# Making keys and values one at a time inside the attention instead of ahead of it

### What does this kernel compute?

```python
def _atrous_attn(q, k, v, num_heads, r):
    ...
    kp = _unfold3(k, r).reshape(B, num_heads, hd, 9, H, W)
    attn = jax.nn.softmax(jnp.einsum('bnchw,bnckhw->bnkhw', qh, kp) * scale, axis=2)
    vp = _unfold3(v, r).reshape(B, num_heads, hd, 9, H, W)
    out = jnp.einsum('bnkhw,bnckhw->bnchw', attn, vp)
    ...
def _window_attn(x_bhwc, qkv_w, proj_w, proj_b, num_heads, r):
    xc = x_bhwc.transpose(0, 3, 1, 2)
    C = xc.shape[1]
    qkv = _conv1x1(xc, qkv_w)
    out = _atrous_attn(qkv[:, :C], qkv[:, C:2 * C], qkv[:, 2 * C:], num_heads, r)
    return jnp.einsum('bhwc,oc->bhwo', out, proj_w) + proj_b
...
n1 = _ln(tx, ln1_w, ln1_b)
t1 = tx + _window_attn(n1, qkv1_w, proj1_w, proj1_b, NUM_HEADS, 1)
t2 = tx + _window_attn(n1, qkv2_w, proj2_w, proj2_b, NUM_HEADS, 2)
t3 = tx + _window_attn(n1, qkv3_w, proj3_w, proj3_b, NUM_HEADS, 3)
```

### Which lines change?

`BEFORE` keeps two q tasks and the k and v of chunks 0 to 2 of dilation 1: 14 tasks. The other 20 of dilation 1 join those of dilations 2 and 3 (84 in all), sorted by a block at which they are due. Each block that has no q task and no projection takes the first one that is allowed there, so no block has more than one. Keys and values of a chunk now alternate; before, the blocks at places 2, 3, 5 and 6 of a strip held values and 5, 6 and 7 keys, and block 5 could hold a key or value task and the two projections. VectorE's low halves now stand ahead of the projection's add and of the normalisation in its loop. The number of tasks and what they compute is as before.

```diff
+FIRST_CHUNKS = 3
+MADE_AHEAD = 6
+NOT_BEFORE = 33
+PROJECT_AT = 5
 def make_tasks():
 
-    keys = [Task("k", 1, c, t) for c in range(NCH) for t in range(CT)]
-    values = [Task("v", 1, c, i) for c in range(NCH) for i in range(2)]
-    before = [Task("q", 1, 0, 0), Task("q", 1, 0, 1)] + keys[:5]
-    for i, v in enumerate(values):
-        before += [v] + keys[5 + i:6 + i]
-    by_r = {r: [st for st in STRIPS if st.r == r] for r in DILATIONS}
-    slots = {st.index: {} for st in STRIPS}
+    before = [Task("q", 1, 0, 0), Task("q", 1, 0, 1)]
+    by_block, taken = {}, set()
     for st in STRIPS:
         if st.index + 1 < len(STRIPS):
-            slots[st.index][0] = [Task("q", STRIPS[st.index + 1].r, st.index + 1, 0)]
-            slots[st.index][1] = [Task("q", STRIPS[st.index + 1].r, st.index + 1, 1)]
-    for r in (2, 3):
-        old = by_r[r - 1]
-        keys = []
+            for t in range(CT):
+                by_block[st.first + t] = [Task("q", STRIPS[st.index + 1].r, st.index + 1, t)]
+        taken |= {st.first, st.first + 1} | ({st.first + PROJECT_AT} if st.index else set())
+    waiting = []
+    for r in DILATIONS:
         for c in range(NCH):
-            last = max(st.index for st in old if rows_read(st)[0] < (c + 1) * CH_ROWS and rows_read(st)[1] >= c * CH_ROWS)
-            keys += [(last + 1, Task("k", r, c, t)) for t in range(CT)]
-        values = [Task("v", r, c, t) for c in range(NCH) for t in range(2)]
-        for st in old + by_r[r]:
-            free = [i for i in (5, 6, 7, 3, 2) if i not in slots[st.index]]
-            if values:
-                many = 2 if r == 3 or st.index > by_r[r - 1][1].index else 4
-                for i in ([i for i in (2, 3, 5, 6) if i in free])[:many]:
-                    if values:
-                        slots[st.index][i] = [values.pop(0)]
-                        free.remove(i)
-            for i in [i for i in free if i >= 5]:
-                if keys and keys[0][0] <= st.index:
-                    slots[st.index][i] = [keys.pop(0)[1]]
-        assert not keys and not values
-    by_block = {}
-    for st in STRIPS:
-        for i, todo in slots[st.index].items():
-            by_block[st.first + i] = todo
+            def reads(st):
+                return rows_read(st)[0] < (c + 1) * CH_ROWS and rows_read(st)[1] >= c * CH_ROWS
+            due = min(st.first for st in STRIPS if st.r == r and rows_read(st)[1] >= c * CH_ROWS) - MADE_AHEAD
+            free = max((st.blocks[-1].index + 1 for st in STRIPS if st.r == r - 1 and reads(st)), default=0)
+            for t in range(2):
+                k, v = Task("k", r, c, t), Task("v", r, c, t)
+                if r == 1 and c < FIRST_CHUNKS:
+                    before += [k, v]
+                else:
+                    waiting += [(due, max(free, due - NOT_BEFORE), k), (due, due - NOT_BEFORE, v)]
+    waiting.sort(key=lambda w: w[0])
+    for n in range(NB):
+        if n in taken:
+            continue
+        able = [w for w in waiting if w[1] <= n]
+        if able:
+            waiting.remove(able[0])
+            assert able[0][0] >= n
+            by_block.setdefault(n, []).append(able[0][2])
+    assert not waiting
     return before, by_block
 
 
 BEFORE, BY_BLOCK = make_tasks()
-PROJECT_AT = 5
 
 ALL = list(BEFORE)
 BEFORE_N = len(BEFORE)
@@ -1192,13 +1197,13 @@
                 for n in range(NB + 5):
                     if n < NB:
                         take_max(b, n)
+                    for task in BY_BLOCK.get(n - 1, []):
+                        low_part(b, task)
                     if n in PROJECT_BY_BLOCK:
                         for t in range(CT):
                             add(b, FIND["p", 0, PROJECT_BY_BLOCK[n], t])
                     if 0 <= n - 4 < NB:
                         normalise(b, n - 4)
-                    for task in BY_BLOCK.get(n - 1, []):
-                        low_part(b, task)
                 for t in range(CT):
                     add(b, FIND["p", 0, len(STRIPS) - 1, t])
 
```

### Where does the old version spend its time?

How to read it: one execution, slowest core, us unless ns; L and a number is a source line. 1 busy time by engine, 2 the same in 40 slices (tenths; PEclk the granted TensorE clock), 3 DMA queues, 4 the chain that set the end, 5 groups by cost and what they waited for, 6 DMA issues and landing times.

```text
span 5148.2 us, 113401 instructions
## 1 busy us (share of the span) xinstructions
PE 4226.5 (82%) x35192; PEld 2539.7 (49%) x35192; DVE 3569.5 (69%) x7339; ACT 3008.8 (58%) x5852; POOL 2767.1 (54%) x3621
## 2 busy tenths in 40 slices
PE   3979988699587998879958899877986789987897
PEld 2446666344235666533423666653432366664343
DVE  4547776599655777669955577657994567765798
ACT  0258888455235888745523688874551368886454
POOL 0027778366203777746610477774660057786565
PEclk6999999899799999989979999998997999998898
DMA  3033433000103343310011434330001143432000
GB/s 147 1 85 90 94 87 83 36 25 24 55 11 90 88 97 85 70 43 25 25 47 21 94 88 99 82 88 12 25 25 47 31 98 89 101 79 73 20 25 22
DMA packets 474524, 312.17 MB, mean 61 GB/s; under 512 B 264964, under 2 KB 453376, under 8 KB 470528
## 3 DMA queue, kind: packets, MB, share of 16 engines
q1 hardware_dynamic: 473984, 305.53, 23.5%
HBM read 147.92 MB, written 74.07 MB: 43 GB/s over the span
## 4 chain that ended last, share of the span: by engine, by line
PE 49%; ACT 17%; issue 13%; DVE 10%; POOL 5%; SPq 3%; DMA 2%; ACTq 0%; DVEq 0%; POOLq 0%
PE bank L945 7%; PE bank L832 7%; PE bank L958 6%; PE bank L929 5%; PE bank L847 5%; DVE bank L1263 4%; ACT room L1341 4%; ACT work L1334 3%; POOL work L651 3%; ACT work L1335 3%; PE bank L754 2%; PE bank L773 2%; PE bank L769 2%; PE bank L759 2%; ACT work L1354 2%
## 5 line engine op out<-in xcount | busy, mean ns | idle before, releaser
L651 POOL TENSOR_TENSOR work<-work 100x512 f16<-100x512 f32 x836 | 965.5, 1155 | 810.9 <-ACT work L1335 676.4
L1263 DVE SCALAR_TENSOR_TENSOR bank<-keys,dw_w,bank 128x512 f32<-128x512 f32 (+2 forms) x1696 | 1175.4, 704 | 100.2 <-PE bank L945 47.8
L1143 DVE TENSOR_REDUCE mx<-bank 128x4 bf16<-128x400 f32 x836 | 479.4, 574 | 306.7 <-PE bank L788 297.3
L847 PE MATMUL bank<-n,qkv_w 128*128 128x512 f16 x2352 | 584.9, 386 | 114.4 <-DVE keys L1165 70.7
L945 PE MATMUL bank<-keys,room 128*128 128x512 f16 (+1 forms) x2304 | 544.0, 382 | 12.8 <-POOL keys L590 12.4
L958 PE MATMUL bank<-room,keys 128*128 128x512 f16 (+2 forms) x1728 | 417.6, 383 | 156.7 <-POOL room L597 150.3
L815 PE MATMUL bank<-work 100*128 100x65 f16 x10032 | 453.7, 195 | 92.5 <-POOL work L651 81.0
L1153 DVE TENSOR_TENSOR work<-bank,rec 64x128 f32<-64x128 f32 x1672 | 482.7, 289 | 40.3
L1341 ACT ACTIVATE room<-bank 4x512 f16<-4x512 bf16 x836 | 493.4, 590 | 23.4 <-PE bank L794 3.2
L1334 ACT ACTIVATE work<-bank 100x512 f16<-100x512 f32 x836 | 495.2, 592 | 10.7 <-PE bank L805 5.1
L1335 ACT ACTIVATE work<-bank 100x512 f32<-100x512 f32 x836 | 498.5, 596 | 0.0
(11 more groups left out here) (151 smaller groups left out, 7719.5 us busy)
## 6 DMA issues: line engine op xcount, KB each, us to landing
work<-vimg SPq DMA_DIRECT2D x836, 101.6 KB
vimg<-work SPq DMA_DIRECT2D x384, 130.0 KB, 2.6
room<-work SPq DMA_DIRECT2D x512, 64.0 KB, 2.1
room<-work SPq DMA_DIRECT2D x288, 72.0 KB, 2.1
g<-x_dram SPq DMA_DIRECT2D x8, 2048.0 KB, 10.1
room<-work SPq DMA_DIRECT2D x512, 32.0 KB, 2.0
room<-x_dram SPq DMA_DIRECT2D x56, 256.0 KB, 3.0
out_dram<-room SPq DMA_DIRECT2D x56, 256.0 KB, 2.2
```

Source lines behind the costliest of these rows:

```text
L651: nc.gpsimd.tensor_tensor(ph[n % 2][:, 1], pb[n % 2], ph[n % 2][:, 0], ALU.subtract).then_inc(weights_low, 1)
L847: last = mm(to[:, :], qkv_w[:, s0, task.r - 1, k, col:col + P], n1[:, s1, k, y:y + (QB - 1) * r + 1:r, :], start=(m == 0), stop=(m == 5))
L1263: last = v.scalar_tensor_tensor(sums, win, dw_w[:, m, k:k + 1], sums, ALU.mult, ALU.add)
```

### How fast was the old version?

| | |
|---|---|
| time, median of 3 runs | 5150.55 us (5149.1 to 5152.76) |
| profiled execution, time | 5150.06 us |
| profiled execution, span | 5148.2 us |
| PE, DVE, ACT, POOL busy, share of the span | 82%, 69%, 58%, 54% |
| PE busy in 500 to 700 us (first image, blocks of dilations 1 and 2) | 186.4 of 200 us, clock 0.97 to 1.00 |
| PE busy in 800 to 850 us (first image, blocks of dilation 3) | 42.3 of 50 us, clock 1.00 |

### What was predicted before the run?

Two banks were taken to bound the stretch ahead of block 0, TensorE the blocks of dilations 1 and 2. Per image -42 + 30 - 9 + 3 = -18 us, -72 us for four: 5079 us, range 5040 to 5120 us.

### Faster or slower?

Run time stayed within half a per cent, down by 0.39%.

The changed kernel takes 5129.46 us (median of 7 runs, 5123.87 to 5136.73) against 5149.1 us before on the same chips: a ratio of 0.9961, 95% interval 0.9949 to 0.9973. It is faster, but by 20 us, where 72 were forecast. The profiled execution's span is 5125.1 us.

What follows compares the result with a forecast made beforehand.

Steps and rivals of the forecast that it cites:

- The head: Ahead of block 0: 34 tasks take 71 us, 2.1 us each; moving 20 away saves 42 us an image.
- the sum of the block's terms: Among the blocks, per image: +30 us for moved tasks, -9 for stores of values, +3 for projections.
- The stores of values: At the head of the blocks: about half of ScalarE's 18.7 us wait for stores goes, 9 us an image.
- The projections: Among the blocks: projections wait for the task one block ahead to leave its bank, some 3 us an image.
- The price of a moved task: In blocks of dilations 1 and 2: six matmuls cost 1.48 us of TensorE, about 30 us for 20 tasks.
- The strongest way to the other side: At each moved task TensorE waits for the bank, 2.1 us again: 5190 us; slower by over 0.2% had chance 0.07.

### Why the gain was smaller than forecast

**What decided it.** The change moves twenty tasks out of the head of the attention, and this pays 43 us an image as forecast. But to allow a task in the block just ahead of a projection it also moves VectorE's low halves in front of the normalisation, and that order costs 74 us of the kernel: with VectorE's old order alone put back (except at the projections, where the new one has to stay), the kernel took 5055.0 us in place of 5129.5. The same order alone, put into the kernel before, made it 100 us slower, 5249.5 us in place of 5149.9. The wait that shows it is TensorE's before weighting the values, ended by the normalisation: 11 us over the whole kernel before, 159 us after, 35 us with the order put back. Second comes a single strip, the last of dilation 2 (strip 15, counted from 0), which holds five values and waits for a store: with its tasks mixed the kernel was 39 us faster.

**The head: right.** The forecast was 71 us for 34 tasks, 2.1 us each, so 42 us less with 14. From the first task's matmul to the first maxima it was 73.7 us before and 30.7 after.

**The step that failed: the sum of the block's terms, +30 us for the moved tasks, -9 for the stores and +3 for the projections.** It came to 24 us an image, and the blocks grew by 37. It has no term for the new order on VectorE, which the diff shows. It counted TensorE's 1.48 us for a moved task and nothing for VectorE and ScalarE, which by their busy shares have room (VectorE was busy 173.9 of 240 us in 400 to 640 us of the changed kernel). But the low half waits for ScalarE's high half of a product that TensorE has just finished, and everything behind it in VectorE's program waits too. In one block of the trace the weighted values lay ready for 2.1 us while VectorE ended its maxima, idled 0.48 us and ran 1.40 us of a key's low halves; then it normalised. The next weighting needs that one bank, so TensorE, which set the pace, went round through the other two engines: 6.07 us for two blocks. With the order put back there are stretches in which blocks with a task run at 2.50 us with TensorE alone on the path. The Trainium skill, page "PSUM — Partial Sum Buffer", section "Engine vs sequencer instructions", says that the queues of ScalarE, VectorE and GpSimd are strictly first in, first out. The trace agrees: the reciprocal begins at 439.53 us, 0.03 us after the low half's end, though its input was there at 437.43.

**The stores of values: near right at the head, but the term forgot where they go.** The forecast took 9 us off for the first strips, where ScalarE had waited 18.7 us for stores. That wait fell to 4.4 us. Strips 0 and 1 became 2.9 us shorter in the first image and 4.5 us on the average of the four, while they hold three more tasks, 4.4 us by the forecast's price. But keys of dilation 3 may not be made before the last readers of the older ones, values may, so by the new rule the last strip of dilation 2 holds five values and no key. There ScalarE waited 8.3 us for a store behind 16 transfers of queries, a projection waited for the bank, and the strip took 33.8 us. With the ten tasks of the last two strips of dilation 2 only permuted, so that the last held three values and two keys, it took 25.1 us and the kernel 5090.6 us, 39 us less.

**The projections: about right outside that strip.** The forecast set 3 us an image for projections that find the bank in use. With the task ahead of them moved back beside them, strips 2 to 9 gained 2.7 us; that the kernel took 5090.9 us with it is mostly the same last strip of dilation 2, which fell to about 27 us.

**The price of a moved task: too high.** One kernel undid three things: VectorE had its old order, the ten tasks of the last two strips of dilation 2 were permuted, and the task ahead of each projection stood beside it. It took 5005.5 us, and the blocks of an image cost 7 us more than before in place of the forecast's 24. In strips 2 to 9 twelve more tasks cost 7.8 us (180.4 to 188.2), 0.65 us each and not 1.48, and TensorE's idle time in these strips fell from 13.6 to 8.6 us: part of the moved work went into idle time. Where the rest of the difference went, no run shows. So the even spread itself is good; the forecast of 5079 us was too low for the kernel as built and too high for the schedule without its side effects. The three side effects cost 124 us together and the rest came out 74 us under the forecast, so that the miss was only 50 us is in part luck. Undone one at a time, the three gained 74, 39 and 39 us, more than 124, as two of them shorten the same strip.

**The strongest way to the other side** was given as TensorE waiting for the task's bank at each moved task, 5190 us. The engines in that loop were the right ones (ScalarE's high half, VectorE's low half), but the bank that TensorE waited for was that of the weighted values.

**Open.** The second strip of dilation 1 took 30.3, 26.9, 30.5 and 26.5 us in the four images of the changed kernel. ScalarE's one wait there for a store of values was 4.4, 2.6, 4.6 and 2.2 us, so the longer times go with the longer waits; why the store lands later in two images, no run shows. Why the new order cost the old schedule more (100 us) than it cost the new one (74 us) is open too.

### What carries over to other kernels?

When a change reorders the instructions of an engine, price each one by what it waits for and by who waits for what stands behind it; an engine with room by its busy share may have none in its order. Work that waits for a product just made belongs behind work whose input is already there. When a scheduler places tasks one by one, look at what kinds end up side by side where its constraints meet: one strip of 25 took most of 39 us here.

### What did the runs show that was not expected?

Moving one step ahead of the two before it in the loop of an engine that is about 70% busy (VectorE, 69% before) cost the kernel before 100 us of 5150.

The stall in the last strip of dilation 2 (strip 15) also cost clock. These are windows of the changed kernel (from:to and length in us; busy us of PE, PEld, DVE, ACT and POOL with their instructions; granted clock; DMA share; GB/s):

```profile
672.00:676.00 4.00, 1.27 (x3) 0.20 (x2) 0.05 (x1) 0.00 (x0) 1.66 (x3) 1.00 0.47 111
676.00:681.00 5.00, 0.00 (x0) 0.00 (x0) 0.70 (x3) 1.19 (x2) 0.00 (x0) 0.76 0.63 157
681.00:684.00 3.00, 2.88 (x4) 1.32 (x5) 0.66 (x2) 0.00 (x0) 0.00 (x0) 0.50 0.56 136
684.00:688.00 4.00, 3.84 (x54) 2.96 (x52) 2.75 (x8) 2.06 (x5) 0.54 (x1) 0.82 0.09 26
688.00:692.00 4.00, 4.00 (x65) 3.78 (x64) 2.30 (x7) 3.95 (x9) 3.88 (x7) 1.00 0.16 37
```

TensorE stood idle from some time before 676 to 681 us; in 681 to 684 us the granted clock is 0.50, the lower of its two levels (1.2 of 2.4 GHz), and it is full again after 688 us. The projection that ran there (L837) took 3.78 us for four matmuls, against 2.00 us in an undisturbed strip (at 327.54 us):

```profile
681.12 3.78 PE bank L837 x4
```

So about 1.8 us of what the strip lost (33.8 us, against 25.1 with its tasks mixed) came after the store had landed.
